# Layer 0 of a gated attention kernel: half sums of value products on GpSimd, products moved on the tensor engine, the router moved on the vector engine

## The chip, the cores and the metric

The kernel runs on one core of a Trainium2 chip. The metric is device time in microseconds, from the start to the end of the program on that core. The program runs on five engines that share on-chip memory (SBUF) and the accumulator banks of the tensor engine (PSUM, eight banks): TensorE (PE) multiplies matrices, VectorE (DVE) and ScalarE (ACT) work element by element, GpSimd (POOL) does small work and some additions, SyncE (SP) starts transfers. Each engine runs its own list of instructions in order; they wait for each other through semaphores.

## The reference

The input is 32 sequences of 64 rows with 512 columns. Two layers run over it. The change touches layer 0 only: a windowed attention whose time axis is the 512 columns, with 8 heads of 8 channels and a window of 16, and then a mixture of 16 experts beside a shared feed-forward part.

```
def windowed_attention(x, cond):            # x, cond: [32, 64, 512], heads 8, window 16
    q, k, v = Wq x + bq, Wk cond + bk, Wv cond + bv          # mix the 64 channels
    dots[h, t, w] = sum_d q[h, d, t] * k[h, d, t + w - 8] * 8 ** -0.5
    attn = softmax(dots, over w)
    out[h, d, t] = sum_w attn[h, t, w] * v[h, d, t + w - 8]
    return Wo out + bo
x = x + tanh(g0) * windowed_attention(layernorm(x), ctx)
h = layernorm(x)
x = x + tanh(g1) * (down(silu(gate(h)) * up(h)) + top-2-of-16 experts(h))
```

Layer 1 (full attention inside each sequence, and a linear layer from 4-bit codes) is left as it was.

## The kernel before

Layer 0 goes over 16 tiles of 128 rows (two sequences each), one tile in a *turn*. Every engine has its own `turn(i)` with the order written out by hand, and the work of tiles i-2 to i+1 is woven into turn i. All arithmetic is float32, so each matmul stands as two records in the trace.

A turn has these parts, by the names of the code:

- *Scores.* `qk` (vector engine, line 742) makes products of q with shifted k for 16 windows in six instructions into three slots `zr`; `scores` (tensor engine) sums them over the channels of a head, in four groups, into PSUM. `scores_max` and what follows make the softmax, with the exponential on ScalarE. `qk` reuses the slots of the value products: its step 0 waits until six of the eight output steps of the turn before have ended (`w_done`), its step 2 for all eight.
- *Outputs.* `spread_round(m)` (tensor engine, four rounds) spreads the weights of a head over its channels in PSUM. `av(i, n)` (vector engine, line 772, eight steps) multiplies them by shifted v: each step writes 128 x 1024 products into half a slot, for four windows and half of the columns. `out_step(n)` (tensor engine, eight steps, eight matmuls each) multiplies them by Wo and adds them up in PSUM banks 6 and 7. Round m writes banks that earlier `av` steps read, so it waits for them (`av_read`).
- *Residual of tile i-1.* `gate_swapped` (ScalarE, line 561) takes the half of the result that stands on swapped partitions into `xo2` after the last output step; `residual` (vector engine, lines 778 and 782) adds both halves to X, and then come the statistics, `root` on GpSimd (lines 400 and 403), and the normalised tile x2 (line 720).
- *Shared part of tile i-1.* x2 is transposed (`turn_x2`), goes through the router (`route`), and through `gate_up` (64 matmuls' records in two halves) and, one turn later, `down` (four matmuls, eight records). `gate_in` and `up_in` (lines 835 and 842) make the activations between. `project_q`, `project_k`, `project_v` (one matmul each) serve the next tile.
- *Router of tile i-1 on the vector engine.* `copy_logits` before the sum of the exponentials, then `top_logits`, `top_experts`, `expert_numbers` and `mark_experts` behind `av` steps 0 to 3.
- GpSimd's turn: `root` twice, `add_ffn(i - 2)` once the first spread round has ended (line 407, an addition of 128 x 512), and `count(i - 1)`.

The tensor engine's order in a turn is: `project_v(i)`, `scores` 0, the four `down` of tile i-2, `scores` 1, `turn_x2`, `project_k(i + 1)`, `route`, `scores` 2, a first eighth of `gate_up`, `scores` 3, the other seven eighths, `project_q(i + 1)`, and the outputs. On the vector engine: `qk` 0 and 1, the residual, `qk` 2 and 3, x2, `qk` 4 and 5, the statistics of the next tile, the softmax, `up_in`, and `av` 0 to 7.

Line 1113 is the helper through which nearly all matmuls go, so groups are told apart by their tiles: an output step reads `w_exp,w_att`, a score `w_exp,work`, a spread `work` with 32 x 256, `gate_up` `work,w_shared`, `down` `w_shared,work`, `project_k` and `project_v` `ctx_t,w_att`. (`w_exp` is the area in which the slots lie, `work` holds most small tiles.)

Of the kernel before, what the change touches and what calls it, by code (L numbers as in the profile page):

```python
# [19 lines left out]
TILES = B * C // P  # L20
# [18 lines left out]
ALU = mybir.AluOpType  # L39
# [8 lines left out]
STEPS, ROUNDS = 8, 4  # L48
# [3 lines left out]
AV_SLOTS = (1, 0), (1, 1), (2, 0), (2, 1), (0, 0), (0, 1), (1, 0), (1, 1)  # L52
GW = 4
SLOT = GW * T
A_LINKS = 3
R_LINKS = 4
LATE_EXPERTS = 5
# [12 lines left out]
def build(nc, a):  # L70
    ctx = ExitStack()
    with ctx:
# [149 lines left out]
        for name in """zeroed small_loaded layer1_loaded shared_loaded iota_done ident_done gates_done gbias_done x_loaded ctx_loaded  # L222
                experts_loaded stats_ready veps_ready rstd_ready a_normed b_normed normed
                late_loaded
                heads_done heads_turned spread_ready q_projected k_projected v_projected q_copied k_copied v_copied
                qk_done d_done diff_read exp_done p_ready bc_done av_read w_done r_read xo2_ready x1_done
                x1_ready a_link x2_stored x2_turned x2T_ready logits_done logits_read r_link routed gated g_done u_done
                tanh_done act_ready act_turned actT_ready down_done xffn_ready ffn_added
                c_link tri_ready counted ranked slots_ready e1_done to_row_ready d_to_tile_ready p_to_tile_ready
                ids_summed ids_ready tables_loaded  # L230
                experts_known picked_ready added
                y_col wl_turned wlT_ready const3_loaded gated_bias bias_added q3_done k3_done xn_ready
                qk3_ready v_done v3_copied prT_ready halves_ready half_mixed top_ready s3_done d_link d3_ready e3_done p3_ready pT_done av_done
                xh_ready wo3_done xo3_ready xo3_added xf_turned xfT_ready y3_done out_ready out_stored""".split():
            S[name] = sem(name)
# [136 lines left out]
        def _(pool):  # L372
# [23 lines left out]
            def root():  # L396
# [5 lines left out]
                pool.sem_clear(s.veps_ready)  # L402
                pool.tensor_tensor(rstd[:, :], veps[:, :], consts[:, 0:1], ALU.pow).then_inc(s.rstd_ready, 1)  # L403

            def add_ffn(i):
                pool.wait_ge(s.xffn_ready, i + 1)
                pool.tensor_tensor(X[:, bass.ds(i, 1), :], X[:, bass.ds(i, 1), :], xffn.unsqueeze(1),  # L407
                                   ALU.add).then_inc(s.ffn_added, 1)
# [12 lines left out]
            def turn(i, before2=True, before=True, after=True):  # L421
                if before:
                    root()
                if after:
                    root()
                if before2:
                    pool.wait_ge(s.bc_done, ROUNDS * i + 1)
                    add_ffn(i - 2)
                if before:
                    count(i - 1)  # L430
# [269 lines left out]
        def _(dve):  # L700
# [144 lines left out]
            def turn(i, before=True, after=True):  # L845
                qk(i, 0)
                qk(i, 1)
                if before:
                    residual(i - 1)
                qk(i, 2)  # L850
                qk(i, 3)
                if before:
                    finish_residual(i - 1)
                for n in range(4, len(QK_STEPS)):
                    qk(i, n)
                if after:
                    start(i + 1)
                    aggregate()
                scores_max(i)
                if after:  # L860
                    finish_start(i + 1)
                if before:
                    copy_logits(i - 1)
                sum_exps(i)
                if before:
                    gate_in(i - 1)
                invert_sums(i)
                normalise_exps(i)
                if before:
                    up_in(i - 1)  # L870
                for n in range(STEPS):
                    av(i, n)
                    if before and n < 4:
                        (top_logits, top_experts, expert_numbers, mark_experts)[n](i - 1)

            start(0)
            aggregate()
# [233 lines left out]
        def _(pe):  # L1111
# [45 lines left out]
            def out_step(n):  # L1157

                par = n % 2
                for w in range(GW):  # L1160
                    for r in range(2):
                        rows = slice(r * C, (r + 1) * C)
                        to = r if w % 2 == 0 else 1 - r
                        ins = mm(ps[to * C:(to + 1) * C, RBANK + w % 2, par * 4 * CT:(par + 1) * 4 * CT],
                                 w_att[rows, 3, rows], half_slot(n)[rows, w * 4 * CT:(w + 1) * 4 * CT],
                                 n == 0 and w < 2, n == STEPS - 1 and w >= 2)
                ins.then_inc(s.w_done, 1)

            def outputs(i, after):

                pe.wait_ge(s.p_ready, 1)
                pe.sem_clear(s.p_ready)
                spread_round(0)
                if after:
                    pe.wait_ge(s.q_copied, i + 2)
                    pe.wait_ge(s.k_copied, i + 2)
                for n in range(STEPS):
                    pe.wait_ge(s.av_read, n + 1)
                    if n == STEPS - 1:
                        pe.sem_clear(s.av_read)  # L1180
                    if n % 2 == 0 and n // 2 + 1 < ROUNDS:
                        spread_round(n // 2 + 1)
                    out_step(n)

            def turn_x2(i):
                pe.wait_ge(s.b_normed, i + 1)
# [18 lines left out]
            def down(i, f):  # L1205
# [3 lines left out]
                if f == 3:  # L1209
                    ins.then_inc(s.down_done, 1)  # L1210

            pe.wait_ge(s.small_loaded, 16 * N_FIRST)
            pe.wait_ge(s.ident_done, 2)
            def turn(i, before2=True, before=True, after=True):
                project_v(i)
                scores(i, 0)
                if before2:
                    for f in range(4):
                        down(i - 2, f)
                scores(i, 1)  # L1220
                if before:
                    turn_x2(i - 1)
                if after:
                    project_k(i + 1)
                if before:
                    pe.wait_ge(s.v_copied, i + 1)
                    route(i - 1)
                scores(i, 2)
# [7 lines left out]
                        gate_up(i - 1, 1, f)  # L1236
                if after:
                    project_q(i + 1)
                outputs(i, after)

            project_q(0)
            project_k(0)
            pe.wait_ge(s.heads_done, 7)
            for f in range(2):
                pe.transpose(ps[:, 0, f * P:(f + 1) * P], heads[:, f, :, :].rearrange("p g j -> p (g j)"),
                             ident[:, :]).then_inc(s.heads_turned, 1)
            pe.wait_ge(s.spread_ready, 2)
            turn(0, before2=False, before=False)
            pe.wait_ge(s.shared_loaded, 16 * 3)
            turn(1, before2=False)  # L1250
            with pe.Fori(2, TILES - 1) as i:
                turn(i)
            turn(TILES - 1, after=False)
            for f in range(4):
                down(TILES - 2, f)
            pe.wait_ge(s.tri_ready, 8)
            pe.wait_ge(s.counted, 2 * TILES - 1)

# [230 lines left out]
```

## Time and profile before

| | |
|---|---|
| median of 3 runs | 974.11 us (973.58 to 974.61) |
| the profiled execution's own time | 976.56 us |
| its span, first to last instruction | 974.7 us |
| layer 0, first to last residual addition | 47 to 557 us |
| busy: tensor, vector, ScalarE, GpSimd | 860.3, 753.9, 262.8, 259.0 us |
| mean granted clock of the tensor engine | 0.961 of full |

A busy time is a sum over instructions; that of the tensor engine is modelled, since its matmuls overlap, and a busy tensor engine need not be at its peak. In a timeline each row is an instruction, or a run of like ones merged (xN), with its start, its duration, and in brackets how long its engine had been idle before it and what ended that.

### The profile page before, as it was taken

How to read it: one execution, taken by the hardware profiler on the slowest of the kernel's cores; microseconds unless marked ns; L12 is line 12 of the kernel's file. 1: busy time of each engine (PE TensorE's matmuls, PEld its weight loads, DVE VectorE, ACT ScalarE, POOL GpSimd, SP SyncE). 2: the span in 40 equal slices, each digit the busy share in tenths (PEclk: the TensorE clock that was granted, in tenths of full speed). 3: DMA queues.
4: the chain of work that ended last, by engine and by line, in shares of the span. 5: the costliest groups of instructions: out<-in, count | busy, mean ns of one | idle time of the engine just before them, and what ended most of it. 6: DMA issues, size and time to landing. Idle time of an engine off the chain costs nothing.

```text
span 974.7 us, 21062 instructions
## 1 busy us (share of the span) xinstructions
PE 860.3 (88%) x7920; PEld 548.1 (56%) x7921; DVE 753.9 (77%) x1080; ACT 262.8 (27%) x473; POOL 259.0 (27%) x347
## 2 busy tenths in 40 slices
PE   4779999999999999999999868999999668899996
PEld 1455666466556556664665556666666354555552
DVE  5778888888888898888888776565555468888873
ACT  1111212112111212121121103444444324454452
POOL 2011011111111110111111215565555134544421
PEclk9779999999999999999999978999999969999999
DMA  6011011101110110000000053444543322332310
GB/s 228 3 64 66 24 43 65 65 0 65 65 54 11 65 65 22 11 32 32 0 22 11 2 187 112 150 129 150 162 140 129 135 76 87 90 113 88 97 43 33
DMA packets 32297, 71.46 MB, mean 73 GB/s; under 512 B 6161, under 2 KB 6289, under 8 KB 32017
## 3 DMA queue, kind: packets, MB, share of 16 engines
q1 hardware_dynamic: 25568, 50.15, 14.7%
q0 software_dynamic: 6400, 20.98, 7.8%
q8 instruction: 16, 0.26, 0.1%
q14 instruction: 9, 0.07, 0.0%
q10 hardware_dynamic: 304, 0.01, 0.0%
HBM read 50.14 MB, written 20.97 MB: 73 GB/s over the span
## 4 chain that ended last, share of the span: by engine, by line
PE 56%; DVE 22%; issue 8%; POOL 7%; DMA 4%; ACT 2%; DVEq 1%; POOLq 0%; SPq 0%; ACTq 0%
PE ps L1113 52%; DVE w_exp L772 4%; PE ps L1117 4%; DVE w_exp L742 3%; DVE stats L703 2%; DMA work<-x_rows,cols 2%; DVE X L1017 2%; POOL rstd L403 2%; POOL work L475 2%; POOL veps L400 2%; DVE X L782 1%; DVE X L778 1%; POOL cols L472 1%; DVE work L720 1%; ACT w_exp L675 1%
## 5 line engine op out<-in xcount | busy, mean ns | idle before, releaser
L1113 PE MATMUL ps<-w_exp,work 128*32 128x256 f32 (+1 forms) x1504 | 207.1, 411 | 14.8 <-DVE w_exp L742 8.2
L772 DVE TENSOR_TENSOR w_exp<-ps,work 128x1024 f32<-128x1024 f32 x128 | 152.8, 1218 | 31.3 <-PE ps L1113 31.2
L1113 PEld LDWEIGHTS ps<-w_exp,work 128*32 128x32 f32 (+1 forms) x1504 | 114.9, 137 | 101.6 <-issue 44.7
L1113 PE MATMUL ps<-w_exp,w_att 64*64 64x256 f32 (+1 forms) x2080 | 143.9, 390 | 11.5 <-ACT w_exp L675 11.5
L742 DVE TENSOR_TENSOR w_exp<-work 128x1024 f32<-128x1024 f32 (+1 forms) x96 | 146.5, 1569 | 4.9 <-ACT work L540 4.9
L1113 PEld LDWEIGHTS ps<-work,w_shared 128*128 128x128 f32 x1024 | 119.7, 196 | 13.1 <-issue 13.1
L1113 PE MATMUL ps<-work,w_shared 128*128 128x128 f32 x1024 | 125.9, 282 | 0.0
L400 POOL TENSOR_SCALAR veps<-mv 128x1 f32<-128x1 f32 x64 | 26.0, 406 | 352.1 <-DVE mv L708 352.1
L1113 PE MATMUL ps<-work 32*128 32x256 f32 (+1 forms) x1152 | 92.5, 392 | 29.2 <-DVE w_exp L772 24.0
L1113 PEld LDWEIGHTS ps<-w_exp,w_att 64*64 64x64 f32 (+1 forms) x2080 | 78.1, 135 | 59.1 <-issue 21.9
L1113 PEld LDWEIGHTS ps<-work 32*128 32x128 f32 (+1 forms) x1152 | 64.7, 189 | 72.3 <-issue 68.1
L1113 PE MATMUL ps<-w_exp 64*64 64x64 f32 (+1 forms) x1152 | 84.9, 277 | 6.4 <-ACT w_exp L665 2.6
L561 ACT ACTIVATE work<-ps,gbias,gates 64x512 f32<-64x512 f32 x32 | 24.8, 774 | 215.3 <-PE ps L1113 214.9
L475 POOL DMA_INDIRECT work<-x_rows,cols x48 | 67.7, 1409 | 38.6 <-POOL cols L472 36.2
L1113 PEld LDWEIGHTS ps<-w_exp 64*64 64x64 f32 (+1 forms) x1152 | 43.0, 150 | 55.0 <-issue 51.8
L992 DVE SCALAR_TENSOR_TENSOR work<-work,ps 128x128 f32<-128x128 f32 x48 | 13.9, 290 | 66.0 <-ACT work L644 66.0
L1113 PE MATMUL ps<-w_shared,work 128*128 128x512 f32 x128 | 61.5, 625 | 0.8 <-DVE work L842 0.8
L1113 PE MATMUL ps<-ctx_t,w_att 128*128 128x512 f32 x96 | 53.5, 641 | 1.5 <-ACT work L601 1.5
L407 POOL TENSOR_TENSOR X<-X,work 128x512 f32 (+1 forms) x16 | 20.2, 1266 | 119.0 <-PE ps L1113 118.9
L403 POOL TENSOR_TENSOR rstd<-veps,consts 128x1 f32<-128x1 f32 x64 | 47.8, 747 | 11.4 <-POOL veps L400 11.4
L703 DVE BATCH_NORM_STATS2 stats<-X 128x6 f32 (+1 forms) x64 | 44.3, 691 | 7.3 <-DVE X L1052 2.9
L573 ACT ACTIVATE ps<-ps 128x1024 f32<-128x1024 f32 x16 | 16.1, 1008 | 118.4 <-DVE ps L750 118.4
(149 smaller groups left out, 1026.9 us busy)
## 6 DMA issues: line engine op xcount, KB each, us to landing
y_slots<-work SPq DMA_DIRECT2D x48, 256.0 KB, 2.8
ctx_t<-in_ctx SPq DMA_DIRECT2D x32, 256.0 KB, 2.6
w_exp<-in_w_gu SPq DMA_DIRECT2D x16, 512.0 KB, 3.8
X<-in_x SPq DMA_DIRECT2D x16, 256.0 KB, 4.0
w_exp<-in_w_dn SPq DMA_DIRECT2D x16, 256.0 KB, 4.4
x_rows<-work SPq DMA_DIRECT2D x16, 256.0 KB, 2.0
out<-w_exp SPq DMA_DIRECT2D x16, 256.0 KB, 2.0
w_shared<-in_w_sgu SPq DMA_DIRECT2D x1, 2048.0 KB, 8.7
```

The source lines that it names most:

```text
L400: pool.tensor_scalar(veps[:, :], mv[:, 1:2], EPS, None, ALU.add).then_inc(s.veps_ready, 1)
L403: pool.tensor_tensor(rstd[:, :], veps[:, :], consts[:, 0:1], ALU.pow).then_inc(s.rstd_ready, 1)
L407: pool.tensor_tensor(X[:, bass.ds(i, 1), :], X[:, bass.ds(i, 1), :], xffn.unsqueeze(1), ALU.add).then_inc(s.ffn_added, 1)
L475: pool.indirect_dma_start(out=xg[u], out_offset=None, in_=x2_rows, in_offset=bass.IndirectOffsetOnAxis(ap=cols[:, u:u + 1], axis=0)).then_ ...
L561: sc.activation(xo2[other], ps[rows, RBANK + 1, :], ACT.Identity, bias=gbias[rows, 0:1], scale=gates[rows, 0:1]).then_inc(s.xo2_ready, 1)
L573: sc.activation(ps[:, SBANK:SBANK + 2, :], ps[:, SBANK:SBANK + 2, :], ACT.Exp, scale=HD ** -0.5).then_inc(s.exp_done, 1)
L703: dve.bn_stats(stats[:, :], src).then_inc(s.halves_ready, 1)
L742: dve.tensor_tensor(zr[slot][:, at * T:(at + nw) * T].rearrange("p (w t) -> p w t", w=nw), q.unsqueeze(1).broadcast_to([P, nw, T]), window ...
L772: dve.tensor_tensor(half_slot(n).rearrange("p (w c t) -> p c w t", w=GW, c=4), ps[:, bank:bank + 2, :].rearrange("p b (h w t) -> p (b h) w ...
L1017: dve.scalar_tensor_tensor(X[:, bass.ds(i, 1), :], yg[:, bass.ds(i, 1), k, :], comb[:, k, bass.ds(i, 1)], X[:, bass.ds(i, 1), :], ALU.mult ...
L1113: return pe.matmul(out, lhsT, rhs, start=start, stop=stop, **kw)
L1117: ins = pe.transpose(out[:, j * P:(j + 1) * P], src[:, j * P:(j + 1) * P], ident[:, :])
```

## The change

Six of the eight value products (`PAIRED = 6`) are halved by GpSimd before the tensor engine reads them: `add_pairs` adds the second 512 columns of the half slot (windows 2 and 3 of the four) to the first, in place, and the output step then has four matmuls in place of eight. The output step waits for `pairs_added` then, not for `av_read`. GpSimd does this between its two roots and `add_ffn`, whose own wait for the first spread round goes away.

On the tensor engine the four `down` now belong to tile i-1, in the same turn as its `gate_up`, and stand among the output steps: two before step 5, one between steps 5 and 6, and one, behind `project_v(i + 1)`, between steps 6 and 7. `project_k(i + 1)` moves ahead of `scores` 1. Spread rounds 1 to 3 are issued as soon as their banks are free by `av_read`, each ahead of the output steps 0, 1 and 2, 3 and 4.

On the vector engine `top_logits` follows `copy_logits`, and the other three router functions follow `up_in`, ahead of `av` 0.

```diff
+PAIRED = 6
...
+            def add_pairs():
+                for n in range(PAIRED):
+                    z = half_slot(n)
+                    pool.wait_ge(s.av_read, n + 1)
+                    pool.tensor_tensor(z[:, 0:SLOT // 4], z[:, 0:SLOT // 4], z[:, SLOT // 4:SLOT // 2],
+                                       ALU.add).then_inc(s.pairs_added, 1)
...
+                add_pairs()
                 if before2:
-                    pool.wait_ge(s.bc_done, ROUNDS * i + 1)
                     add_ffn(i - 2)
...
                     copy_logits(i - 1)
+                    top_logits(i - 1)
...
                     up_in(i - 1)
+                    top_experts(i - 1)
+                    expert_numbers(i - 1)
+                    mark_experts(i - 1)
                 for n in range(STEPS):
                     av(i, n)
-                    if before and n < 4:
-                        (top_logits, top_experts, expert_numbers, mark_experts)[n](i - 1)
...
             def out_step(n):
-                for w in range(GW):
+                if n < PAIRED:
+                    pe.wait_ge(s.pairs_added, n + 1)
+                    if n == PAIRED - 1:
+                        pe.sem_clear(s.pairs_added)
+                else:
+                    pe.wait_ge(s.av_read, n + 1)
+                    if n == STEPS - 1:
+                        pe.sem_clear(s.av_read)
+                last_w = GW // 2 if n < PAIRED else GW
+                for w in range(last_w):
...
+            def outputs(i, before, after):
+                pe.wait_ge(s.p_ready, 1)
+                pe.sem_clear(s.p_ready)
+                spread_round(0)
+                if after:
+                    pe.wait_ge(s.q_copied, i + 2)
+                    pe.wait_ge(s.k_copied, i + 2)
+                for m in range(1, ROUNDS):
+                    pe.wait_ge(s.av_read, 2 * m - 1)
+                    spread_round(m)
+                    for n in ((0,), (1, 2), (3, 4))[m - 1]:
+                        out_step(n)
+                if before:
+                    pe.wait_ge(s.av_read, 6)
+                    down(i - 1, 0)
+                    down(i - 1, 1)
+                out_step(5)
+                if before:
+                    down(i - 1, 2)
+                out_step(6)
+                if after:
+                    project_v(i + 1)
+                if before:
+                    down(i - 1, 3)
+                out_step(7)
...
-            def turn(i, before2=True, before=True, after=True):
-                project_v(i)
+            def turn(i, before=True, after=True):
                 scores(i, 0)
-                if before2:
-                    for f in range(4):
-                        down(i - 2, f)
-                scores(i, 1)
-                if before:
-                    turn_x2(i - 1)
                 if after:
                     project_k(i + 1)
-                if before:
+                scores(i, 1)
+                if before:
+                    turn_x2(i - 1)
                     pe.wait_ge(s.v_copied, i + 1)
                     route(i - 1)
...
             project_k(0)
+            project_v(0)
...
-            for f in range(4):
-                down(TILES - 2, f)
```

The old `outputs`, which ran the eight output steps one behind the other with the spread rounds between them, is removed, and the loop over the turns begins at tile 1.

## Rows read from the trace of the kernel before

**Rows 1.** First part of the page: busy time of each engine, its share, instructions.

```profile
...
PE 860.3 (88%) x7920; PEld 548.1 (56%) x7921; DVE 753.9 (77%) x1080; ACT 262.8 (27%) x473; POOL 259.0 (27%) x347
...
```

**Rows 2.** Timeline, outputs of turn 7: start, duration, engine, line, operation, [idle <-releaser].

```profile
...
271.74 1.15 PE L1113 MATMUL ps<-work 32*128 32x256 f32 x16
...
273.02 1.22 DVE L772 TENSOR_TENSOR w_exp<-ps,work 128x1024 f32<-128x1024 f32 x1 [0.84 <-PE ps L1113]
273.20 1.27 POOL L407 TENSOR_TENSOR X<-X,work 128x512 f32 x1 [7.86 <-PE ps L1113]
...
274.39 1.15 PE L1113 MATMUL ps<-work 32*128 32x256 f32 x16 [1.50 <-DVE w_exp L772]
...
281.39 3.74 PE L1113 MATMUL ps<-w_exp,w_att 64*64 64x256 f32 x64
...
```

**Rows 3.** Timeline of the vector engine, where the outputs of turn 8 begin.

```profile
...
306.55 1.23 DVE L772 TENSOR_TENSOR w_exp<-ps,work 128x1024 f32<-128x1024 f32 x1 [0.84 <-PE ps L1113]
...
```

**Rows 4.** One turn's length: PE, PEld, DVE, ACT, POOL busy, clock, DMA share, GB/s.

```profile
...
270.00:303.53 33.53, 31.60 (x348) 20.08 (x348) 29.65 (x40) 6.30 (x9) 4.79 (x7) 1.00 0.13 47
...
```

**Rows 5.** Timeline, from the end of the outputs of turn 7 to the softmax of turn 8.

```profile
...
285.06 1.12 PE L1113 MATMUL ps<-ctx_t,w_att 128*128 128x512 f32 x2
285.27 1.57 ACT L561 ACTIVATE work<-ps,gbias,gates 64x512 f32<-64x512 f32 x2 [12.82 <-PE ps L1113]
286.07 0.74 DVE L778 SCALAR_TENSOR_TENSOR X<-ps,gates,X 128x512 f32 x1
...
286.94 0.69 DVE L782 TENSOR_TENSOR X<-X,work 128x512 f32 x1
...
287.21 3.70 PE L1113 MATMUL ps<-w_shared,work 128*128 128x512 f32 x8
...
288.60 0.18 DVE L708 BATCH_NORM_AGGREGATE mv<-stats 128x2 f32<-128x6 f32 x1
...
288.97 1.00 POOL L400 TENSOR_SCALAR veps<-mv 128x1 f32<-128x1 f32 x1 [9.76 <-DVE mv L708]
...
290.15 1.30 POOL L403 TENSOR_TENSOR rstd<-veps,consts 128x1 f32<-128x1 f32 x1 [0.18 <-POOL veps L400]
...
291.77 0.55 DVE L720 TENSOR_SCALAR work<-X,mv,rstd 128x512 f32 x1 [0.74 <-POOL rstd L403]
...
298.00 1.23 DVE L748 TENSOR_REDUCE work<-ps 128x64 f32<-128x1024 f32 x1 [0.30 <-PE ps L1113]
...
301.57 1.23 DVE L754 TENSOR_REDUCE work<-ps 128x64 f32<-128x1024 f32 x1 [0.55 <-ACT ps L573]
...
```

**Rows 6.** Last part of the page: transfers, count, size, us from issue to landing.

```profile
...
ctx_t<-in_ctx SPq DMA_DIRECT2D x32, 256.0 KB, 2.6
...
```

**Rows 7.** Timeline of the vector engine, turns 14 and 15, and the last router.

```profile
...
507.73 1.22 DVE L772 TENSOR_TENSOR w_exp<-ps,work 128x1024 f32<-128x1024 f32 x1 [0.84 <-PE ps L1113]
...
534.19 1.23 DVE L748 TENSOR_REDUCE work<-ps 128x64 f32<-128x1024 f32 x1 [2.90 <-PE ps L1113]
...
542.73 1.23 DVE L772 TENSOR_TENSOR w_exp<-ps,work 128x1024 f32<-128x1024 f32 x1 [0.84 <-PE ps L1113]
...
564.16 0.09 DVE L820 MATCH_VALUE_LOAD work<-work 128x8 f32 x1
...
564.70 0.37 DVE L830 TENSOR_SCALAR onehot<-work 128x16 f32<-128x16 f32 x2
...
```

**Rows 8.** Timeline of the tensor engine in turn 1, after its idle stretch.

```profile
...
52.29 1.94 PE L1113 MATMUL ps<-w_exp,work 128*32 128x256 f32 x16 [3.83 <-DVE w_exp L742]
...
```

**Rows 9.** A stretch of 1 us in turn 1, columns as in rows 4.

```profile
...
52.00:53.00 1.00, 0.71 (x8) 0.40 (x12) 0.24 (x2) 0.00 (x0) 0.66 (x1) 0.50 0.57 219
...
```

**Rows 10.** Timeline of the vector engine in turn 1, where the softmax begins.

```profile
...
63.28 1.22 DVE L748 TENSOR_REDUCE work<-ps 128x64 f32<-128x1024 f32 x1 [4.36 <-PE ps L1113]
...
```

**Rows 11.** Timeline of the tensor engine in turn 15.

```profile
...
528.38 1.03 PE L1113 MATMUL ps<-work 128*128 128x16 f32 x8 [0.78 <-ACT work L536]
...
```

**Rows 12.** A stretch of 1 us in turn 15, columns as in rows 4.

```profile
...
530.00:531.00 1.00, 1.00 (x12) 0.22 (x4) 1.00 (x1) 0.00 (x0) 0.00 (x0) 0.50 0.00 0
...
```

More of the change, by code:

```diff
@@ L225, in build @@
                 heads_done heads_turned spread_ready q_projected k_projected v_projected q_copied k_copied v_copied
-                qk_done d_done diff_read exp_done p_ready bc_done av_read w_done r_read xo2_ready x1_done
+                qk_done d_done diff_read exp_done p_ready bc_done av_read pairs_added w_done r_read xo2_ready x1_done
                 x1_ready a_link x2_stored x2_turned x2T_ready logits_done logits_read r_link routed gated g_done u_done
@@ L1167, in out_step @@
                 ins.then_inc(s.w_done, 1)
[L1169 to L1183, printed above, removed]
             def turn_x2(i):
@@ L1210, in down @@
                     ins.then_inc(s.down_done, 1)
+            def outputs(i, before, after):
[23 more added lines that the diff above has]
+                out_step(7)
             pe.wait_ge(s.small_loaded, 16 * N_FIRST)
             pe.wait_ge(s.ident_done, 2)
-            def turn(i, before2=True, before=True, after=True):
-                project_v(i)
+            def turn(i, before=True, after=True):
                 scores(i, 0)
-                if before2:
-                    for f in range(4):
-                        down(i - 2, f)
+                if after:
+                    project_k(i + 1)
                 scores(i, 1)
@@ L1222, in turn @@
                     turn_x2(i - 1)
-                if after:
-                    project_k(i + 1)
-                if before:
                     pe.wait_ge(s.v_copied, i + 1)
@@ L1238, in turn @@
                     project_q(i + 1)
-                outputs(i, after)
+                outputs(i, before, after)
             project_q(0)
             project_k(0)
+            project_v(0)
             pe.wait_ge(s.heads_done, 7)
@@ L1247, in _ @@
             pe.wait_ge(s.spread_ready, 2)
-            turn(0, before2=False, before=False)
+            turn(0, before=False)
             pe.wait_ge(s.shared_loaded, 16 * 3)
-            turn(1, before2=False)
-            with pe.Fori(2, TILES - 1) as i:
+            with pe.Fori(1, TILES - 1) as i:
                 turn(i)
             turn(TILES - 1, after=False)
-            for f in range(4):
-                down(TILES - 2, f)
             pe.wait_ge(s.tri_ready, 8)
```

## The prediction

> **What bounds the kernel now.** I read the page first: the tensor engine is busy for 88% of the span and the vector engine for 77% [rows 1]. These shares cover stages with different limits, so I went to the one that changes. The start of `av` 0 returns every 33.53 us, from 273.02 to 306.55 [rows 2, 3], and so do the other rows of turns 2 to 14. In one such length the tensor engine is busy for 31.60 us and the vector engine for 29.65 [rows 4]. Both look nearly full. The reader is to see that neither is a plain bound: what sets the length of a turn is a chain that passes through both. The timeline shows that chain, which I cut at two points.
>
> From `av` 0 to the residual's second addition (273.02 to 286.94) it is 13.92 us [rows 2, 5]. In it the tensor engine works nearly without a break from spread round 1 at 274.39 to the end of output step 7 at 281.39 + 3.74 = 285.13, which is 12.11 after `av` 0. Then ScalarE makes the swapped half, 285.27 to 286.84, and the vector engine, which came to the residual at 286.07 by its own work, 13.05 after `av` 0, makes the second addition at 286.94 [rows 2, 5]. Both arms arrive together here: a later output step 7 moves this addition by as much, and an earlier one moves it by nearly nothing.
>
> From that addition to the next `av` 0 (286.94 to 306.55) it is 19.61 us. The vector engine sets it: its idle stretches there are short hand-overs, 0.74 for `rstd`, 0.30 for the scores, 0.55 for the exponentials and 0.84 for spread round 0 [rows 3, 5]. Work taken from the tensor engine in this part shortens the turn by nothing.
>
> **The change part by part.** I lay the new outputs out from `av` 0 = 0, with hand-overs read from rows: vector to tensor engine 0.15 (274.24 to 274.39), tensor to vector engine 0.13 (272.89 to 273.02) [rows 2], vector engine to GpSimd 0.19 (288.78 to 288.97), and from GpSimd 0.32 (291.45 to 291.77) [rows 5].
>
> *Halved output steps.* Four steps take 3.74 [rows 2], one 0.94, a half one 0.47 if half of the matmuls cost half. Six halves save 2.8 us of the tensor engine. The saving is between 0 and 2.8; I take the full one, since the matmuls of a step are alike.
>
> *The additions.* Each is 128 x 512, as `add_ffn` is, which took 1.27 beside an `av` of 1.22 [rows 2]; I take 1.27. They run one behind the other once `av` has delivered: six are 7.6 us on an engine that is busy for 4.79 of 33.53 [rows 4]. A cheaper addition gives nothing, since `av` sets the pace; the upper bound stands under the rivals.
>
> *Order of the outputs.* A spread round can only follow the `av` that frees its banks, so two `av` take 1.22 + 0.15 + 1.15 + 0.13 = 2.65: `av` 2, 4, 6 start at about 2.6, 5.2, 7.9, and `av` 7 ends near 10.3. The additions end at 2.7, 4.0, 5.3, 6.6, 7.9 and 9.2. On the tensor engine spread 1 runs from 1.4, step 0 at 3.0, spread 2 at 4.0, step 1 at 5.1, step 2 at 5.6, spread 3 at 6.6, step 3 at 7.7, step 4 from 8.2 to 8.7. Its waits in between add up to some 1.6 us. Then comes what is moved.
>
> *The moved products.* Four `down` are 3.70 us, 0.93 each, and `project_v` is 1.12 [rows 5], together 4.8. They stood behind output step 7, where the vector engine's chain covered them; now they stand ahead of it, and the waits of the tensor engine, all but some 0.5 us ahead of step 5, lie before them. Two `down` end at 10.6, step 5 at 11.0, `down` 2 at 12.0, step 6 (full, 0.94) at 12.9, `project_v` at 14.0, `down` 3 at 14.9, step 7 at 15.8. Against 12.11 that is 3.7 us later: 4.8 moved in, 2.8 saved, 1.6 of waits. `qk` 0 needs step 5, and two `qk` take some 2.3 (288.78 to 291.03) [rows 5], so the vector engine comes to the residual at 13.4 and waits there for step 7. Behind step 7 stand ScalarE's 1.57 [rows 5] and the addition, at 17.6 in place of 13.92. Everything on the vector engine is queued behind that addition, so the turn grows by the same 3.7. Bounds: 3.3 to 4.1, for hand-overs of GpSimd that differ.
>
> Transfers: the next context tile is loaded once `project_v` has ended, and `project_k` needs it. It lands in 2.6 us [rows 6], so at 16.8; `project_k` must also wait for ScalarE's half near 17.5. The SyncE queue holds nothing longer ahead of it. I cost it at nothing; its cover is that wait.
>
> *The router ahead of `av` 0.* Run back to back, the last router took from 564.16 to 564.70 + 0.37, 0.91 us [rows 7]. The vector engine waited 0.84 for `av` 0 anyway [rows 2], so this costs 0.1. `top_logits` falls into the 0.55 of waiting for the exponentials [rows 5]: nothing. What it frees between the `av` steps is worth nothing either, as the spread rounds set their pace.
>
> *The tensor engine after step 7.* `scores` 0 ends at 16.9, `project_k` runs from 17.6 to 18.6, and `scores` 1 needs `qk` 3, which ended 4.1 after the second addition (291.03 against 286.94) [rows 5] and now ends near 21.7: 3 us of idling where the four `down` stood. Turn 1 of the kernel before has no `down` and shows what may follow: after 3.83 us of idling [rows 8] the granted clock was 0.50, the lower of its two levels [rows 9], `scores` 1 took 1.94, and the vector engine waited 4.36 us for the scores [rows 10], against 0.30 [rows 5]: a price of 4.06. Turn 15, which has no `project_k` between the transposes and `route`, had the clock at 0.50 after only 0.78 of idling [rows 11, 12] and a wait of 2.90 [rows 7]: a price of 2.6. In the turns between, which have both, the clock stays at 1.00 [rows 4]. I take the fall as happening in each turn, at 3.3, between the two; bounds 0 and 4.06.
>
> The Trainium skill ("TensorE: Matmul & The Clock Gate", section "HAM oscillation — how this bites in real kernels") warns of idle gaps between bursts of matmuls, after which the array starts each burst at half rate. Turn 1 agrees. Turn 15 fell after 0.78 us, sooner than that warning reads. Read strictly, a gap with work on both sides may pass, and the sum would be the first rival's 1028; by the two rows it is 1075.
>
> **The sum.** A turn goes from 33.53 to 33.53 + 3.7 + 0.1 + 3.3 = 40.6, 7.1 more. That holds for the 13 lengths from `av` 0 of turn 1 to that of turn 14: 92.3. From turn 14 to 15 it was 542.73 - 507.73 = 35.0 [rows 7], since the clock fell there already: 5.6 more. The outputs of turn 15 have no `project_v`: 2.6 more. Turns 0 and 1 up to `av` 0 of turn 1 have no `down`, and the clock falls there anyway [rows 9]: nothing, give or take 2. Together 100.5 us. The profiled execution took 976.56 us, its span being 974.7, and would take 1077; it lies 2.4 above the median of the runs, 974.11, from which the forecast is 1075.
>
> **Rivals.** *The clock stays up* (chance 0.19). Then only the later step 7 counts: 13 x 3.8 + 2.2 + 2.6 = 54, so 1028. For it: 3 us is less than the 3.83 of turn 1, and `project_k` lies ahead of it. Against it: turn 15.
>
> *The moved products only fill waits* (0.08). The tensor engine is the busiest, and if additions and spread rounds leave it enough waits ahead of steps 5 to 7, step 7 could end before 12.1; then the vector engine alone sets the first part, without its router between the `av` steps, and comes to the residual at 10.3 + 2.3 = 12.6 in place of 13.05: 0.5 off each of 14 turns, 967. It decides at 4.8 - 2.8 = 2.0 us of waits filled by the moved work; I count 0.5. A gain of the full 2.8 in a turn has no path, since the second part is the vector engine's.
>
> *GpSimd is locked out while an `av` runs* (0.05). An addition would then cost 1.27 + 1.22 until `av` 7 ends; step 5 would start near 15 in place of 10.6 and the turn grow by 4.4 more: about 1135. Against it: the 1.27 of `add_ffn` was measured beside an `av` [rows 2].
>
> **How the numbers follow.** The forecast has 0.67. Prices of 2.6 and 4.06 give 1065 and 1086, and 0.4 us a turn for the hand-overs widens that to 1060 and 1092, its own range. The range takes the first rival in with the same 0.4: 1022 to 1092. A case of no change has 0.01. So faster by over 0.2% (about what a measurement of this kernel can tell from no change) has 0.08, within it 0.01, slower 0.91.
>
> **What would show it.** Right: the vector engine idles some 2.4 us ahead of the residual's first addition (line 778 now), and about 0.9 ahead of the second for ScalarE; output step 7 ends 15 to 16 us after `av` 0; the additions take 1.27 us and hold up steps 0, 2 and 4 alone; the clock is below 1 between `scores` 1 and 3, with a wait of 2 to 4 us ahead of the scores' maximum. Wrong: a turn below 36 us, output step 7 within 13 us of `av` 0, or a clock of 1.00 in all middle turns, which leaves 1028.

## The result: a turn of 40.96 us in place of 33.53

The changed kernel takes 1081.38 us (median of 4 runs, 1078.98 to 1083.89) against 973.85 us of the kernel before on the same chip: a ratio of 1.1106, 95% interval 1.1084 to 1.1128. The forecast was 1075 us in a range of 1022 to 1092. Here and below a median is over all runs of a kernel, while a ratio leaves out the runs that lie more than 1.5% above the fastest of the same kernel.

The page of the changed kernel, its span, the busy times and the granted clock in 40 slices:

```profile
...
span 1082.1 us, 19659 instructions
...
PE 887.1 (82%) x7152; PEld 545.0 (50%) x7153; DVE 761.5 (70%) x1080; ACT 261.0 (24%) x473; POOL 377.4 (35%) x443
...
PEclk8788988988988988988988988799999987999999
...
```

and the row of the clock on the page of the kernel before:

```profile
...
PEclk9779999999999999999999978999999969999999
...
```

The tensor engine is busy for 82% of a longer span, with fewer instructions; its busy time rose from 860.3 to 887.1 us [rows 1] although the change took matmuls away. The row of the clock tells why: in the kernel before it is at 9 from the fourth slice on through layer 0, and now two of every three slices there have an 8.

One turn's length, from `av` 0 to `av` 0, and two stretches of 2 us in the turn before that one (columns as in rows 4):

```profile
...
319.05:360.01 40.96, 33.89 (x298) 20.23 (x298) 30.14 (x41) 6.18 (x9) 12.22 (x13) 0.88 0.11 38
...
298.00:300.00 2.00, 0.00 (x0) 0.00 (x0) 1.96 (x2) 0.00 (x0) 1.82 (x2) 0.74 0.02 6
...
304.00:306.00 2.00, 2.00 (x13) 1.73 (x17) 2.00 (x3) 0.00 (x0) 0.00 (x0) 0.50 0.00 0
...
```

The turn takes 40.96 us. GpSimd is busy for 12.22 us in place of 4.79 [rows 4], the additions; the vector engine's work is the same 30 us. The clock of the turn is 0.88. It falls to 0.50 in a stretch in which the tensor engine does nothing (298 to 300), and is still there at 304 to 306.

The outputs of a middle turn in the timeline, `av` 0 at 319.05. The lines of the code have moved: the helper of the matmuls is now line 1124, `qk` 751, `av` 781, the residual 787 and 791, `mark_experts` 839, and the additions are line 411.

```profile
...
318.77 0.37 DVE L839 TENSOR_SCALAR onehot<-work 128x16 f32 x2 [0.15 <-DVE work L834]
319.05 2.35 DVE L781 TENSOR_TENSOR w_exp<-ps,work 128x1024 f32<-128x1024 f32 x2
320.35 7.58 POOL L411 TENSOR_TENSOR w_exp<-w_exp 128x512 f32<-128x512 f32 x6 [12.46 <-DVE w_exp L781]
...
321.62 7.34 DVE L781 TENSOR_TENSOR w_exp<-ps,work 128x1024 f32<-128x1024 f32 x6 [0.22 <-PE ps L1124]
321.67 0.66 PE L1124 MATMUL ps<-w_exp,w_att 64*64 64x256 f32 x8
...
322.90 1.15 PE L1124 MATMUL ps<-work 32*128 32x256 f32 x16 [0.56 <-DVE w_exp L781]
...
325.39 1.15 PE L1124 MATMUL ps<-work 32*128 32x256 f32 x16 [0.32 <-DVE w_exp L781]
...
327.49 1.99 PE L1124 MATMUL ps<-w_shared,work 128*128 128x512 f32 x4
...
330.00 1.12 PE L1124 MATMUL ps<-w_shared,work 128*128 128x512 f32 x2
330.13 2.36 DVE L751 TENSOR_TENSOR w_exp<-work 128x1024 f32<-128x1024 f32 x2 [1.17 <-PE ps L1124]
...
332.08 1.12 PE L1124 MATMUL ps<-ctx_t,w_att 128*128 128x512 f32 x2
...
333.04 1.02 PE L1124 MATMUL ps<-w_shared,work 128*128 128x512 f32 x2
...
333.99 1.09 PE L1124 MATMUL ps<-w_exp,w_att 64*64 64x256 f32 x16
...
335.01 1.07 PE L1124 MATMUL ps<-w_exp,work 128*32 128x256 f32 x16
...
335.23 1.57 ACT L570 ACTIVATE work<-ps,gbias,gates 64x512 f32<-64x512 f32 x2 [16.77 <-PE ps L1124]
335.29 0.75 DVE L787 SCALAR_TENSOR_TENSOR X<-ps,gates,X 128x512 f32 x1 [2.79 <-PE ps L1124]
...
336.83 0.69 DVE L791 TENSOR_TENSOR X<-X,work 128x512 f32 x1 [0.80 <-ACT work L570]
...
```

Read it against [rows 2, 5]. The six additions run in one piece of 7.58 us from 320.35, within 0.2 us of the end of `av` 0. Two `down` stand at 327.49, then step 5; `down` 2 at 330.00, step 6, `project_v` at 332.08, `down` 3, and output step 7 from 333.99 until `scores` 0 begins at 335.01. Step 7 so ends 16.0 us after `av` 0, in place of 12.11. The vector engine has its two `qk` done near 332.5 and idles 2.79 us ahead of the residual, then 0.80 more for ScalarE; the second addition comes at 17.78 in place of 13.92.

Behind that, on the tensor engine, the two products around the gap:

```profile
...
336.86 1.12 PE L1124 MATMUL ps<-ctx_t,w_att 128*128 128x512 f32 x2 [0.77 <-ACT work L570]
340.98 1.93 PE L1124 MATMUL ps<-w_exp,work 128*32 128x256 f32 x16 [3.00 <-DVE w_exp L751]
...
```

and on the vector engine the scores' maximum and the next `av` 0:

```profile
...
351.45 1.22 DVE L757 TENSOR_REDUCE work<-ps 128x64 f32<-128x1024 f32 x1 [3.86 <-PE ps L1124]
...
360.01 2.35 DVE L781 TENSOR_TENSOR w_exp<-ps,work 128x1024 f32<-128x1024 f32 x2
...
```

The tensor engine idles 3.00 us (the stretch from 298 to 300 above is the same gap one turn earlier), `scores` 1 then takes 1.93 in place of 1.07, and the vector engine waits 3.86 us for the last scores, against 0.30 [rows 5]. From the second addition to the next `av` 0 it is 23.18 us in place of 19.61.

### The profile page after: what moved, and what is told of

It is laid out like the page before. It is cut to its first block, busy times and chain, and to the rows that moved or that the text cites. A ratio compares the mean times of both kernels' runs of the same rounds, so it can differ in the third digit from the quotient of the medians.

```text
span 1082.1 us, 19659 instructions
## 1 busy us (share of the span) xinstructions
PE 887.1 (82%) x7152; PEld 545.0 (50%) x7153; DVE 761.5 (70%) x1080; ACT 261.0 (24%) x473; POOL 377.4 (35%) x443
## 4 chain that ended last, share of the span: by engine, by line
PE 51%; DVE 28%; issue 8%; ACT 5%; DMA 4%; POOL 3%; DVEq 1%; POOLq 0%; another core or an unknown queue 0%; ACTq 0%; SPq 0%
PE ps L1124 47%; DVE w_exp L781 5%; PE ps L1128 4%; DVE w_exp L751 3%; DMA work<-x_rows,cols 2%; DVE X L1028 2%; DVE stats L712 2%; DVE ps L759 2%; DVE work L757 2%; POOL work L484 2%; ACT ps L582 2%; ACT work L570 1%; DVE X L791 1%; POOL cols L481 1%; DVE work L851 1%
## 5 line engine op out<-in xcount | busy, mean ns | idle before, releaser
L1124 PE MATMUL ps<-w_exp,work 128*32 128x256 f32 (+1 forms) x1504 | 230.5, 485 | 54.8 <-DVE w_exp L751 48.0
L411 POOL TENSOR_TENSOR w_exp<-w_exp 128x512 f32<-128x512 f32 x96 | 119.9, 1270 | 208.2 <-DVE w_exp L781 207.1
L1124 PE MATMUL ps<-work 32*128 32x256 f32 (+1 forms) x1152 | 106.4, 409 | 53.8 <-DVE w_exp L781 37.6
L1124 PEld LDWEIGHTS ps<-work,w_shared 128*128 128x128 f32 x1024 | 130.3, 210 | 18.3 <-issue 18.3
L1124 PE MATMUL ps<-work,w_shared 128*128 128x128 f32 x1024 | 136.8, 297 | 0.0
L1124 PEld LDWEIGHTS ps<-work 32*128 32x128 f32 (+1 forms) x1152 | 77.6, 207 | 95.2 <-issue 62.2
L1124 PE MATMUL ps<-w_exp,w_att 64*64 64x256 f32 (+1 forms) x1312 | 111.3, 403 | 13.2 <-ACT w_exp L684 11.5
L1124 PEld LDWEIGHTS ps<-w_exp,w_att 64*64 64x64 f32 (+1 forms) x1312 | 44.9, 135 | 76.8 <-issue 46.8
L757 DVE TENSOR_REDUCE work<-ps 128x64 f32<-128x1024 f32 x16 | 19.6, 1224 | 60.6 <-PE ps L1124 60.6
L1128 PE MATMUL ps<-ident,work 128*128 128x128 f32 x256 | 45.0, 315 | 10.2 <-DMA work<-x_rows,cols 5.8
```

What stands on the lines that cost most here:

```text
L411: pool.tensor_tensor(z[:, 0:SLOT // 4], z[:, 0:SLOT // 4], z[:, SLOT // 4:SLOT // 2], ALU.add).then_inc(s.pairs_added, 1)
L757: dve.tensor_reduce(smax, sv.rearrange("p w t -> p t w"), AX.X, ALU.max).then_inc(s.a_link, 1)
L1124: return pe.matmul(out, lhsT, rhs, start=start, stop=stop, **kw)
L1128: ins = pe.transpose(out[:, j * P:(j + 1) * P], src[:, j * P:(j + 1) * P], ident[:, :])
```

## The experiments

Each kernel is built on the changed one unless it says otherwise. Theory A is that of the prediction: the moved products make output step 7 late, and the gap that they leave behind it lets the clock fall. Theory B is that GpSimd's additions hold the output steps up. Theory C is that the clock falls because `project_k` left its place between the transposes and the router product. Ratios are against the kernel before, with 95% intervals. The diffs are shortened: they name groups of matmuls in their order and not the lines of the code.

### All products back in the order of before

```diff
 outputs:
-    down 0, down 1, step 5, down 2, step 6, project_v, down 3, step 7
+    step 5, step 6, step 7
 turn:
+    project_v(i)
     scores(i, 0)
-    project_k(i + 1)
+    down(i - 2, 0 to 3)
     scores(i, 1)
     turn_x2(i - 1)
+    project_k(i + 1)
```

> The changed kernel with the tensor engine's order of before: project_v at the start of the turn, the four down of tile i-2 behind scores 0, project_k behind the transposes; additions, early spread rounds and the router ahead of av 0 stay. Theory A (the moved products make output step 7 late, and their absence behind it lets the clock fall): step 7 ends some 11.4 us after av 0 in place of 16, the residual's second addition comes at 13.2, 0.7 before that of the kernel before, the clock stays up; a turn of 32.9 us, 965 us in all, faster than both kernels. Theory B (GpSimd's additions hold up the output steps): most of the loss stays, 1040 us or more. Theory C (the clock falls because project_k no longer stands between the transposes and the router product): the clock stays up here too, so this run does not tell it from A.

Measured: 963.05 us, 0.9892 [0.9868, 0.9916]. It beats both kernels. Its output steps 5 to 7 on the tensor engine in one row (8 records of the half step and 16 of each full one), and then its vector engine from `av` 0 to `av` 0:

```profile
...
307.85 2.39 PE L1124 MATMUL ps<-w_exp,w_att 64*64 64x256 f32 x40 [0.51 <-POOL w_exp L411]
...
```

```profile
...
298.83 2.35 DVE L781 TENSOR_TENSOR w_exp<-ps,work 128x1024 f32<-128x1024 f32 x2
...
311.09 0.74 DVE L787 SCALAR_TENSOR_TENSOR X<-ps,gates,X 128x512 f32 x1
311.98 0.69 DVE L791 TENSOR_TENSOR X<-X,work 128x512 f32 x1 [0.15 <-ACT work L570]
...
323.05 1.23 DVE L757 TENSOR_REDUCE work<-ps 128x64 f32<-128x1024 f32 x1 [0.30 <-PE ps L1124]
...
331.60 2.35 DVE L781 TENSOR_TENSOR w_exp<-ps,work 128x1024 f32<-128x1024 f32 x2
...
```

The tensor engine waits 0.51 us for the fifth addition and is done with step 7 near 310.2, 11.4 after `av` 0. The second addition of the residual follows at 13.15, the wait for the scores is 0.30 and the turn 32.77 us. So the additions, with the early spread rounds and the router ahead of `av` 0, are worth having when the products stay where they were: A holds, B falls. No run has the early spread rounds without the additions in this order, so how the 0.76 us a turn divide between the two isn't shown. And the middle turns are only half of the gain: of the 13.8 us that it gains, in the profiled executions, from `av` 0 of the first turn to that of the last, 6.7 lie in the 13 middle lengths, 4.8 between turns 0 and 1, where the clock is back at 1.00 by 56 us and not only by 62, and 2.3 between turns 14 and 15, where it does not fall. Why it does better in these two turns stays open.

### Both products directly behind step 7

```diff
-    down 0, down 1, step 5, down 2, step 6, project_v, down 3, step 7
+    step 5, step 6, step 7, project_v, down 0 to 3
```

> The changed kernel with project_v and the four down of tile i-1 directly behind output step 7; project_k stays ahead of scores 1. Theory A: step 7 ends 11.4 us after av 0, the idle gap ahead of scores 1 is filled, so the clock stays up: about 966 us. Theory C: the gap of some 0.8 us between the transposes and the router product lets the clock fall in each turn as in turn 15 of the kernel before, at 2.6 us a turn: about 1000 us, with the granted clock below 1 between scores 2 and 3. Theory B: 1040 us or more.

Measured: 973.83 us, 0.998 [0.9949, 1.0012], with runs from 964.81 to 983.68. Nothing of the loss is left, as A has it, but the gain isn't there either. Turns of 33.07 and 35.20 us alternate through most of the layer. Spread round 1 of a longer turn, and two stretches of it, during the outputs and at the gap ahead of the router product:

```profile
...
305.48 1.15 PE L1124 MATMUL ps<-work 32*128 32x256 f32 x16 [1.51 <-DVE w_exp L781]
...
```

```profile
...
309.00:310.00 1.00, 1.00 (x15) 0.35 (x7) 0.04 (x1) 0.00 (x0) 1.00 (x2) 0.50 0.00 0
...
326.00:330.00 4.00, 3.43 (x40) 2.64 (x44) 3.91 (x4) 0.42 (x1) 0.00 (x0) 1.00 0.15 55
...
```

The clock falls, but among the output steps, right behind the wait of 1.51 us ahead of spread round 1. At the gap of 0.78 us, where C puts the fall, it is 1.00. No theory had this place, and why it falls in one turn and not in the next, with the same work, stays open.

### `down` alone, and `project_v` alone, behind step 7

```diff
 down_behind:
-    down 0, down 1, step 5, down 2, step 6, project_v, down 3, step 7
+    step 5, step 6, project_v, step 7, down 0 to 3
 v_behind:
+    down 0, down 1, step 5, down 2, step 6, down 3, step 7, project_v
```

> The changed kernel with the four down behind output step 7; project_v stays between steps 6 and 7. Theory A: step 7 ends at 12.4 us, 0.3 later than before the change, and the down fill the gap ahead of scores 1, so the clock stays up: about 980 us. Theory C: the clock falls at the gap ahead of the router product, 2.6 us a turn: about 1015 us. Theory B: 1040 us or more.

Measured: 981.16 us, 1.0063 [1.0042, 1.0085], in turns of 34.0 us; A said 980. The transposes and the router product there:

```profile
...
331.08 0.66 PE L1128 MATMUL ps<-ident,work 128*128 128x128 f32 x4 [0.22 <-DVE work L729]
332.51 1.04 PE L1124 MATMUL ps<-work 128*128 128x16 f32 x8 [0.78 <-ACT work L545]
...
```

The gap of 0.78 us stands between them as in turn 15 of the kernel before [rows 11], and `route` takes its 1.04, and the clock is 1.00 over the 40 us from 300 to 340. All middle turns but one stay within 0.1 of 34.0. The one takes 35.58; its vector engine waits 1.88 us for the scores, ahead of the maximum at 406.29, in place of 0.30. There the clock is 0.50 from 402 to 404 us, right behind the same gap of 0.78 us, which ends at 400.51. So the place that C names can let the clock fall, at 1.6 us, but it did so in one middle turn of this kernel and not in each; what decides it isn't shown. As the cause of the fall in the changed kernel C falls: the clock is down there before the transposes, in the gap of 3.00 us.

> The changed kernel with project_v alone behind output step 7; the four down stay among the steps. Theory A: step 7 is 1.0 us earlier, at 15.0, and the turn shorter by 1.0; the clock still falls: about 1066 us. Theory C: the same. Theory B: no gain, 1081 us.

Measured: 1038.74 us, 1.0657 [1.0599, 1.0716], 27 us below what A gave. Its `project_k` and `scores` 1, two stretches of 2 us, and its residual and scores' maximum:

```profile
...
312.81 1.12 PE L1124 MATMUL ps<-ctx_t,w_att 128*128 128x512 f32 x2 [1.91 <-DMA ctx_t<-in_ctx]
314.74 1.94 PE L1124 MATMUL ps<-w_exp,work 128*32 128x256 f32 x16 [0.81 <-DVE w_exp L751]
...
```

```profile
...
314.00:316.00 2.00, 1.26 (x12) 0.60 (x16) 1.25 (x3) 0.00 (x0) 1.11 (x1) 0.53 0.57 216
...
318.00:320.00 2.00, 1.53 (x20) 1.36 (x24) 2.00 (x2) 0.33 (x1) 0.00 (x0) 1.00 0.00 0
...
```

```profile
...
309.05 0.75 DVE L787 SCALAR_TENSOR_TENSOR X<-ps,gates,X 128x512 f32 x1 [1.94 <-PE ps L1124]
...
322.67 1.22 DVE L757 TENSOR_REDUCE work<-ps 128x64 f32<-128x1024 f32 x1 [1.30 <-PE ps L1124]
...
```

The turn is 37.55 us, 3.4 shorter than that of the changed kernel, where A gave 1.0 for the earlier step 7; the wait ahead of the residual is 0.85 shorter (2.79 to 1.94), which is that term. The idling is cut in two, 1.91 us for the context tile, whose load now starts later, and 0.81. The clock still falls, but is back at 1.00 by 318, and the vector engine waits 1.30 us for the scores in place of 3.86. The other 2.56 us are therefore the clock's: its price depends on when it comes back (why it comes back sooner here isn't shown), and taking over the price of the changed kernel was the mistake in that expectation.

### The gap filled with work that nothing reads

```diff
     project_k(i + 1)
+    for _ in range(3):
+        mm(ps[:, 1, :], w_att[:, 1, :], ctx_t[:, :])
     scores(i, 1)
     turn_x2(i - 1)
+    mm(ps[:, 1, :], w_att[:, 1, :], ctx_t[:, :])
```

> The changed kernel with matmuls that nothing reads: three of 128x512 ahead of scores 1, where the tensor engine idles 3.0 us, and one between the transposes and the router product, where it idles 0.8; they write bank 1, which is free there. Theory A: the order of the outputs and step 7 at 16 us stay, the clock stays at 1.00, and the vector engine's wait ahead of the scores' maximum falls from 3.86 to some 0.3 us: 3.5 us a turn less, about 1032 us. If the late scores come from the order alone and not from the clock, no gain, 1081 us or more.

Measured: 1037.66 us, 1.0642 [1.0613, 1.0672]. The second addition of the residual and the scores' maximum:

```profile
...
315.53 0.75 DVE L787 SCALAR_TENSOR_TENSOR X<-ps,gates,X 128x512 f32 x1 [2.79 <-PE ps L1124]
317.08 0.69 DVE L791 TENSOR_TENSOR X<-X,work 128x512 f32 x1 [0.80 <-ACT work L570]
...
328.14 1.23 DVE L757 TENSOR_REDUCE work<-ps 128x64 f32<-128x1024 f32 x1 [0.30 <-PE ps L1124]
...
```

More work makes the kernel 44 us faster; the last turn, in which nothing is filled, still takes 41.7 us, which is most of the 6 us by which it missed A's figure. The residual comes as late as in the changed kernel (waits of 2.79 and 0.80), the wait for the scores is 0.30 again, and the turn is 37.41 us: 3.55 less. This separates the two terms of A: 3.55 us a turn is the clock's, what is left above 33.53 is the late step 7's, 3.88.

### No additions

```diff
-PAIRED = 6
+PAIRED = 0
```

> The changed kernel with no additions: all eight output steps in full, all else as changed. Theory A: six steps are 0.47 us longer and some waits for GpSimd go, so step 7 ends some 17.4 us after av 0 in place of 16: 1.3 us a turn more, about 1100 us. Theory B (the additions hold up the steps): back to 1000 us or less.

Measured: 1113.97 us, 1.1422 [1.1391, 1.1454]. A gave the direction and 19 of the 33 us. In a middle turn of 43.22 us (such turns alternate with some of about 42.4), with `av` 0 at 289.57, `qk`, the second addition of the residual and the scores' maximum:

```profile
...
302.42 2.36 DVE L751 TENSOR_TENSOR w_exp<-work 128x1024 f32<-128x1024 f32 x2 [2.47 <-PE ps L1124]
...
309.12 0.69 DVE L791 TENSOR_TENSOR X<-X,work 128x512 f32 x1 [0.80 <-ACT work L570]
324.24 1.22 DVE L757 TENSOR_REDUCE work<-ps 128x64 f32<-128x1024 f32 x1 [4.35 <-PE ps L1124]
...
```

The wait ahead of `qk` 0 grows from 1.17 to 2.47 us, and that for the scores from 3.86 to 4.35. The second addition of the residual comes 19.55 us after `av` 0 in place of 17.78: 1.77 of the 2.26 us of this turn are the later step 7, where A gave 1.3, and 0.49 the clock, which A left as it was. B is refuted a second time: with the moved products in place the additions shorten the turn.

### The router alone, the additions alone

```diff
 router_alone, on the kernel before:
     copy_logits(i - 1)
+    top_logits(i - 1)
 ...
     up_in(i - 1)
+    top_experts(i - 1), expert_numbers(i - 1), mark_experts(i - 1)
-    the four behind av 0 to av 3
```

> The kernel before with the router ahead of av 0 and nothing else. Theory A has it at 0 to 0.1 us a turn, since the vector engine waits 0.84 us for the first spread round anyway: 974 to 976 us, no change that can be measured. Rival: it delays av 0 by its full 0.9 us in each of 15 turns, 987 us.

Measured: 973.46 us, 1.0001 [0.9984, 1.0018], turns of 33.54 us. By itself the move does nothing.

The second kernel has the products in the order of before and the router behind `av` 0 to 3, so of the change only the additions and the early spread rounds:

> The kernel before with the additions and the early spread rounds and nothing else: products in the order of before, router behind the av steps. Theory A: the router between the av steps makes each av some 0.1 to 0.4 us later, so output step 7 ends 11.7 to 12 us after av 0: 0 to 0.4 us a turn better than before, 968 to 974 us, and slower than with the router ahead. Theory B: slower than before by 1 us a turn or more, above 988 us.

Measured: 978.35 us, 1.0056 [1.0034, 1.0078], turns of 34.05 us: 15 us more than with the router ahead, and slower than the kernel before. Neither theory gave this. `av` 3, `mark_experts` and `av` 4 to 7 on the vector engine, and GpSimd's additions in two pieces:

```profile
...
310.26 1.22 DVE L781 TENSOR_TENSOR w_exp<-ps,work 128x1024 f32<-128x1024 f32 x1
311.39 1.49 DVE L839 TENSOR_SCALAR onehot<-work 128x16 f32 x2
312.79 4.84 DVE L781 TENSOR_TENSOR w_exp<-ps,work 128x1024 f32<-128x1024 f32 x4
...
```

```profile
...
307.74 5.10 POOL L411 TENSOR_TENSOR w_exp<-w_exp 128x512 f32<-128x512 f32 x4 [8.91 <-DVE w_exp L781]
314.08 2.50 POOL L411 TENSOR_TENSOR w_exp<-w_exp 128x512 f32<-128x512 f32 x2 [1.24 <-DVE w_exp L781]
...
```

The two small instructions of `mark_experts`, 128 x 16, take 1.49 us, against 0.37 in the changed kernel: the first 0.27, the second 1.30. The second ends at 312.87, just behind the fourth addition, which ends at 312.84. `av` 4 is late by that, and the fifth addition with it.

### `mark_experts` alone behind `av` 3

```diff
     up_in(i - 1)
     top_experts(i - 1)
     expert_numbers(i - 1)
-    mark_experts(i - 1)
     for n in range(STEPS):
         av(i, n)
+        if before and n == 3:
+            mark_experts(i - 1)
```

On the fastest kernel above, with all products back.

> The fastest kernel so far (additions, early spread rounds and router ahead, products in the order of before: 32.77 us a turn) with mark_experts alone put back behind av 3; the rest of the router stays ahead of av 0. In the kernel with the whole router behind the av steps the pair of mark_experts took 1.49 us in place of 0.36, while GpSimd added. Theory D (the additions shut that instruction out until one of them ends): it takes some 1.5 us here too, av 4 starts 1.1 us later or more, a turn of 33.9 us, some 978 us. Rival (it is the length of the router between the av steps that made that kernel slow): mark_experts takes 0.4 us, a turn of 32.9 us, 963 to 966 us.

Measured: 977.27 us, 1.0044 [1.0025, 1.0063], turns of 34.01 us. The first four additions and `mark_experts`:

```profile
...
308.02 5.06 POOL L411 TENSOR_TENSOR w_exp<-w_exp 128x512 f32<-128x512 f32 x4 [8.91 <-DVE w_exp L781]
...
311.56 1.55 DVE L839 TENSOR_SCALAR onehot<-work 128x16 f32 x2
...
```

`mark_experts` takes 1.55 us and ends, at 313.11, with the fourth addition, at 313.08. So two instructions that need 0.37 us cost 1.24 us a turn when they meet an addition. The Trainium skill ("SBUF — State Buffer", section "Who interferes with whom") says that the vector engine and GpSimd share a pair of ports that one instruction holds to its end, that a `tensor_scalar` may need both, and that a vector instruction with at most one SBUF input, outside the modes that take two ports, does not contend. The runs agree: the `av` steps, which read PSUM and one SBUF tile, keep their 1.22 us beside six additions, and `mark_experts`, a `tensor_scalar`, waits for one to end. That it is this port is the page's word; the runs show only who waits for whom.

## Why the prediction was right

*The chain.* That a later output step 7 moves the residual, and the turn, by as much was the step on which the forecast rested. It holds in `filled`, where nothing else is left, and in `down_behind`, where a step 7 that is 0.45 us later (12.56 after `av` 0 in place of 12.11) gives turns of 34.0, 0.47 longer.

*Step 7.* `qk` 0 was forecast near 11.1 us after `av` 0 and starts at 11.08. Step 7 was forecast at 15.8, measured 16.0; second addition at 17.6, measured 17.78; 3.86 us a turn in place of 3.7. The additions took 1.26 each, costed at 1.27. What was wrong is the pace: the spread rounds were to hold up the `av` steps in pairs, at 2.65 us each, but they did so only once, by 0.22 us ahead of `av` 2, and the last six `av` steps ran in one piece of 7.34 us. The tensor engine waited for `av` and not the other way round, steps 0 to 4 came 0.2 to 0.4 us earlier than laid out, and of the sign that the additions hold up steps 0, 2 and 4 only step 0 is left. It did not change the time, since step 5 and what follows it came within 0.3 us of their places. The 2.3 us for two `qk`, and the end at 291.03, rest on this row of the kernel before:

```profile
...
288.70 2.33 DVE L742 TENSOR_TENSOR w_exp<-work 128x1024 f32<-128x1024 f32 x2
...
```

The whole price of moving the products is larger than 3.86: `filled` and `products_back`, both with the clock up in most turns, have the products in these two places and differ by 37.41 - 32.77 = 4.64 us a turn, and the rest of the change gives 33.53 - 32.77 = 0.76 back.

*The clock.* That the gap lets the clock fall in each turn was forecast and holds. The price was forecast at 3.3 us and measured as 3.55 by `filled`, but that it came so near is in part luck. It was the middle of two prices, and the one of turn 15 was misread. The vector engine waits 2.90 us there partly because it comes earlier: the last turn has no statistics of a next tile. From the second addition, in the row

```profile
...
521.58 0.69 DVE L782 TENSOR_TENSOR X<-X,work 128x512 f32<-128x512 f32 x1
...
```

to the scores' maximum at 534.19 [rows 7] it is 12.61 us, against 11.06 in a middle turn [rows 5], a price of 1.55 and not 2.6. The middle would then have been 2.8, and the forecast near 1068. And the price isn't fixed: a fall costs 1.0 in `v_behind` and 1.6 in the one long turn of `down_behind`. That `project_k` was missing between the transposes and the router product does not by itself bring a fall: `down_behind` has the same gap of 0.78 us and keeps its clock in all middle turns but one. What the runs show is that a gap of 3.00 us drops it in every middle turn, that gaps of 1.91 and 0.81 us do so too, and that in `both_behind` it fell among the outputs, behind a wait of 1.51 us, in every second turn. The Trainium skill ("TensorE: Matmul & The Clock Gate", section "HAM oscillation — how this bites in real kernels") warns of idle gaps between bursts and named the right danger here; read as strictly as the prediction puts it, it would have given the first rival, 1028, and that is out by 53 us.

*The router* was costed at 0.1 and is worth 0.0 alone. That "what it frees between the `av` steps is worth nothing either" was wrong: beside the additions it is worth 15 us (978.35 against 963.05), since it takes `mark_experts` out of their way (`mark_late` shows 14 of the 15). This did not enter the sum, because the forecast only took the change as a whole.

*The sum.* The 13 middle lengths gave 7.43 us each, 96.6, in place of 92.3; from turn 14 to 15 it was 5.9 more (5.6 forecast); the start took 1.4 more and the end 3.4 (2.6 forecast): 107.3, the difference of the spans, 1082.1 - 974.7 = 107.4. Of the 7 us missing from the sum 4.3 lie in the middle turns (0.16 of step 7 and 0.25 of the clock, less the router's 0.1), 1.4 at the start and 1.2 in the last turn and the end.

*The rivals.* The clock did not stay up. The moved products filled next to no waits: 4.8 us of them made step 7 4.6 us later, since the tensor engine's waits lay ahead of the first of them. GpSimd was not locked out by the `av` steps: six additions took 7.58 us beside them. Contention does show elsewhere: `mark_experts` waits for an addition where it stands between the `av` steps, and in `products_back` GpSimd's two small additions of `count` take 1.21 and 0.97 us beside `qk`, in place of 0.22 each.

## What to carry to other kernels

Before work is moved into an engine's waits, find the instruction for which the other engines wait, and ask on which side of it the waits lie: 4.8 us of products moved ahead of output step 7 cost 4.6 us a turn although they only changed places, and the additions and early spread rounds gave back only 0.8. Then ask what covered the place that they left: here the gap let the clock fall, which cost nearly as much again, so that even matmuls that nothing reads were better than idling. And when a second engine takes over part of the work, look for small instructions of the first that meet it: with the same additions the kernel was 1.1% faster or 0.4% slower than before, by where two instructions of 0.2 us stood.

## What had not been expected of the hardware

- A vector instruction on 128 x 16 elements that takes 0.23 us lasted up to 1.31 us when it met a GpSimd addition of 128 x 512, while `av` steps of 128 x 1024 beside the same additions kept 1.22 us.
- The granted clock fell to 0.50 among output steps, behind a wait of 1.5 us, in every second turn of one kernel and in two turns of another (34.97 and 33.71 us among turns of 32.77), with the same waits and work in each turn.
- A gap of 0.78 us ahead of the router product let the clock fall in turn 15 of the kernel before and in one middle turn of `down_behind`, and left it at 1.00 in the other middle turns of `down_behind` and in turn 15 of `products_back`.
- With the clock back earlier in the turn, the same fall cost 1.0 us in place of 3.55.
